# Layer-2 experts: two weight slots split during the attention, splits in two parts, nine shared tiles ahead of the routed ones

**Trace summary.** The page is one execution under the profiler, slowest core; times in us unless marked ns, Lnnn a source line. Parts: engine busy times, 40 slices in busy tenths (PEclk is TensorE's granted clock), DMA queues, the critical chain, the costliest instruction groups (busy, mean ns, idle before and its releaser), DMA issues. The chain is left out here.

```text
span 2404.2 us, 37425 instructions
## 1 busy us (share of the span) xinstructions
PE 2028.1 (84%) x12669; PEld 1710.4 (71%) x12676; DVE 1509.7 (63%) x3484; ACT 1113.8 (46%) x2445; POOL 905.5 (38%) x695
## 2 busy tenths in 40 slices
PE   5889855469999899999879988958997897996895
PEld 5788843257777677777658877757997897775784
DVE  6988878657888877777645115663443446665565
ACT  4777734446767677777511433312332232221442
POOL 5666523344454444545300000027224424211762
PEclk9999977679999999999989999958998998897898
DMA  5010000010000000000035001013222304310323
GB/s 186 14 60 15 6 1 0 23 63 5 10 5 10 23 5 10 5 10 1 1 126 196 0 15 38 9 75 121 73 76 106 108 26 118 128 48 35 100 86 145
DMA packets 52567, 125.21 MB, mean 52 GB/s; under 512 B 13028, under 2 KB 28525, under 8 KB 49078
## 3 DMA queue, kind: packets, MB, share of 16 engines
q1 hardware_dynamic: 35222, 95.02, 11.4%
q0 software_dynamic: 6816, 18.62, 2.4%
q10 hardware_dynamic: 10368, 9.44, 1.3%
HBM read 99.59 MB, written 23.48 MB: 51 GB/s over the span
## 5 line engine op out<-in xcount | busy, mean ns | idle before, releaser
L999 POOL TENSOR_TENSOR c_probs<-c_probs,c_rsums 128x1024 f32<-128x1024 f32 x128 | 242.3, 1894 | 259.4 <-DVE c_rsums L1085 259.4
L1089 DVE TENSOR_TENSOR c_probsT<-bank,c_probsT 128x1024 fp32r<-128x1024 f32 x128 | 156.0, 1219 | 137.9 <-ACT c_probsT L1205 137.7
L116 POOL TENSOR_TENSOR rstd<-var,minus_half 128x2 f32<-128x2 f32 (+2 forms) x44 | 39.0, 885 | 482.3 <-DVE var L104 482.3
L1200 ACT ACTIVATE c_probs<-bank,c_negmax 128x512 f32<-128x512 f32 x256 | 174.5, 685 | 45.1 <-DVE c_negmax L1081 44.4
L1205 ACT ACTIVATE c_probsT<-bank 128x1024 fp32r<-128x1024 f32 x128 | 131.4, 1026 | 83.0 <-PE bank L1339 83.0
L401 POOL TENSOR_TENSOR a_probs<-a_probs,a_rsums 128x1024 f32<-128x1024 f32 x64 | 121.8, 1904 | 116.6 <-DVE a_rsums L472 116.6
L1081 DVE TENSOR_REDUCE c_negmax<-bank 128x2 f32<-128x1024 f32 x128 | 156.0, 1218 | 3.3 <-PE bank L1330 1.4
L1339 PE MATMUL bank<-ident,c_probs 128*128 128x128 f32 x1024 | 136.5, 277 | 15.3 <-POOL c_probs L999 8.1
L1354 PE MATMUL bank<-c_probsT,c_v 128*128 128x256 f32 x1024 | 141.2, 291 | 9.7 <-DVE c_probsT L1089 3.9
L1354 PEld LDWEIGHTS bank<-c_probsT,c_v 128*128 128x128 f32 x1024 | 129.3, 193 | 20.2 <-issue 11.9
L1339 PEld LDWEIGHTS bank<-ident,c_probs 128*128 128x128 f32 x1024 | 114.2, 142 | 32.6 <-issue 20.0
(11 more groups left out here) (491 smaller groups left out, 6061.0 us busy)
## 6 DMA issues: line engine op xcount, KB each, us to landing
f_w_stage<-in_L_w SPq DMA_DIRECT2D x9, 2176.0 KB, 7.7
d_pieces<-in_L_tw SPq DMA_DIRECT2D x32, 512.0 KB, 4.6
h_w_stage<-in_L_w SPq DMA_DIRECT2D x8, 1024.0 KB, 6.8
x_sorted<-zero SPq DMA_DIRECT2D x1, 4864.0 KB, 21.1
y_sorted<-f_y ACTq DMA_DIRECT2D x38, 128.0 KB, 1.7
f_xs<-x_sorted ACTq DMA_DIRECT2D x34, 128.0 KB, 2.0
c_w_stage<-in_L_w SPq DMA_DIRECT2D x8, 512.0 KB, 4.4
c_ctxT<-in_ctxT SPq DMA_DIRECT2D x16, 256.0 KB, 2.8
```

What stands on the lines that cost most here:

```text
L999: pool.tensor_tensor(probs[:, U % NB], probs[:, U % NB], rsums[:, U % 4].unsqueeze(2).to_broadcast([P, 2, SK]), ALU.mult)\
L1089: dve.tensor_tensor(probsT[:, :, 1, U % TPB], turned_p, probsT[:, :, 0, U % TPB].bitcast(F32), ALU.subtract)\
L1200: act.activation(probs[:, U % NB, par], s_p[U % 2][:, par], ACT.Exp, bias=negmax[:, U % 4, par:par + 1], accum_out=sums[:, U % 4, par:par ...
```

**Timings so far.**

| what | before |
| --- | --- |
| busy share of the span: TensorE, VectorE, ScalarE, GpSimd | 84%, 63%, 46%, 38% |
| mean granted TensorE clock, share of full speed | 0.92 |
| layer-2 attention, last X written, to expert stage, first norm | 1572.06 us, 1574.88 us |
| last matmul of the expert stage starts | 2024.5 us |
| load of one expert's weights, 2176 KB, issue to landing | 7.7 us |
| ScalarE copy 128 x 1024 (another stage) | 1026 ns |
| VectorE tensor_tensor 128 x 1024 (another stage) | 1219 ns |

**Reference program.**

```python
x = x + _L2_xattn_ref(_layernorm(x), ctx_1024, ctx_1024, ...)   # one head, softmax, sigmoid gate
x = x + _L2_ffn_ref(_layernorm(x), sg, su, sd, rg, ru, rd, wr, rb)

def _expert(h, g, u, d):                       # H = 256, I = 704
    return silu(h @ g.T) * (h @ u.T) @ d.T
def _L2_ffn_ref(x, sg, su, sd, rg, ru, rd, wr, rb):
    logits = x @ wr.T + rb                     # 7 routed experts
    scores, idx = top_k(softmax(logits), 2)
    w = scores / scores.sum(), put at idx
    out = _expert(x, sg, su, sd)               # the shared expert, for every token
    for e in range(7):
        out = out + w[..., e:e + 1] * _expert(x, rg[e], ru[e], rd[e])
    return out
```

**Change tried.** The block that loads and splits weights is opened around both the attention and the expert stage. The shared expert's weights and those of expert 0 are loaded in the attention; ScalarE makes the high parts there and VectorE the low parts, half a slot per pair of batches. The loops of SyncE, VectorE and ScalarE over the pairs are unrolled. In the expert stage GpSimd's split of each later expert has two parts, the in-projection columns (2816 of 4352) as soon as the in-projections of the expert two before are over, the down-projection columns after its last down projection. Norms go in groups of four tiles instead of eight; the first in-projection of the shared expert stands ahead of the router's products on TensorE and the second one behind them; nine shared tiles run ahead of the routed ones and seven behind. The code for the other, unused kind of expert layer goes.

```diff
-            with sp.Fori(0, B // 2) as i:
+            for i in range(B // 2):
                 for a in range(2):
                     sp.wait_ge(ctx_used[a], i + 1)
-                    sp.dma_start(ctxT[:, a], d["ctxT"][:, bass.ds((2 * i + a) * KD, KD), :]).then_inc(ctx_loaded[a], 16)
+                    sp.dma_start(ctxT[:, a], d["ctxT"][:, (2 * i + a) * KD:(2 * i + a + 1) * KD, :]).then_inc(ctx_loaded[a], 16)
+                if i % 2 == 0:
+                    load_expert(sp, ex, d, i // 2)
 
...
+                low_early(dve, ex, i)
                 for a in range(2):
...
                     keep_k(i + 1)
+                    high_early(act, ex, i + 1)
 
             keep_k(0)
-            with act.Fori(0, B // 2 - 1) as i:
+            high_early(act, ex, 0)
+            for i in range(B // 2 - 1):
                 do_pair(i, last=False)
...
+def layer2_weights(nc, sh, ctx):
+    ex = Shared()
+    ex.w_stage = ctx.enter_context(nc.sbuf_tensor("f_w_stage", [P, W2], F32))
+    ex.w_split = ctx.enter_context(nc.sbuf_tensor("f_w_split", [P, SLOTS2, 2, W2], F32R))
+    ex.w_loaded, ex.w_high, ex.w_low, ex.w_taken, ex.w_in_ready, ex.w_ready = semaphores(
+        nc, ctx, "f", "w_loaded w_high w_low w_taken w_in_ready w_ready")
+    return ex
+
+
+def load_expert(sp, ex, d, s):
+    if s:
+        sp.wait_ge(ex.w_ready, s)
+    sp.dma_start(ex.w_stage[:], d["L2_w"][:, (s - 1) % NE, 0:W2]).then_inc(ex.w_loaded, 16)
+
+
+def early_part(i):
+    return i // 2, slice(i % 2 * (W2 // 2), (i % 2 + 1) * (W2 // 2))
+
+
+def high_early(act, ex, i):
+    s, cols = early_part(i)
+    act.wait_ge(ex.w_loaded, 16 * s + 16)
+    act.activation(ex.w_split[:, s, 0, cols], ex.w_stage[:, cols], ACT.Copy).then_inc(ex.w_high, 1)
+
+
+def low_early(dve, ex, i):
+    s, cols = early_part(i)
+    dve.wait_ge(ex.w_high, i + 1)
+    dve.tensor_tensor(ex.w_split[:, s, 1, cols], ex.w_stage[:, cols], ex.w_split[:, s, 0, cols].bitcast(F32), ALU.subtract)\
+       .then_inc(ex.w_low, 1)
+    if i % 2:
+        dve.wait_ge(ex.w_low, i + 1)
+        dve.sem_inc(ex.w_in_ready, 1)
+        dve.sem_inc(ex.w_ready, 1)
...
-        OWN, LAST = (7, 9) if gated else (0, 0)
+        OWN, LAST = 9, 7
+        LN, NG = 4, NT // 4
...
+        xnT_p = [bank[5], bank[6]], [bank[3], bank[4]]
+        EXP_AT, WEIGH_AT = 2, 4
...
+            load_expert(sp, ex, d, 2)
...
             def split(s):
                 pool.wait_ge(w_loaded, 16 * s + 16)
-                if gated and s == SLOTS:
+                k, e = s % SLOTS2, s - SLOTS2 - 1
+                if s == SLOTS2:
+                    pool.wait_ge(in_ps, N_IN * OWN)
+                else:
+                    pool.wait_ge(in_ps, pool.value_load(in_ends[0:1, e:e + 1], min_val=N_IN * (OWN + 1), max_val=N_IN * (OWN + TILES)))
+                pool.sem_inc(w_taken, 1)
+                pool.tensor_copy(w_split[:, k, 0, 0:WIN], w_stage[:, 0:WIN]).then_inc(w_high, 1)
+                pool.wait_ge(w_high, 2 * s + 1)
+                pool.tensor_tensor(w_split[:, k, 1, 0:WIN], w_stage[:, 0:WIN], w_split[:, k, 0, 0:WIN].bitcast(F32), ALU.subtract)\
+                    .then_inc(w_in_ready, 1)
+                if s == SLOTS2:
                     pool.wait_ge(down_ps, OWN)
-                elif s >= SLOTS:
-                    e = s - SLOTS - (1 if gated else 0)
+                else:
                     pool.wait_ge(down_ps, pool.value_load(ends[0:1, e:e + 1], min_val=OWN + 1, max_val=OWN + TILES))
                 pool.sem_inc(w_taken, 1)
-                k = s % SLOTS
-                pool.tensor_copy(w_split[:, k, 0], w_stage[:]).then_inc(w_high, 1)
-                pool.wait_ge(w_high, s + 1)
-                pool.tensor_tensor(w_split[:, k, 1], w_stage[:], w_split[:, k, 0].bitcast(F32), ALU.subtract).then_inc(w_ready, 1)
-
-            pool.wait_ge(xn_ready, NT // GROUP)
-            split(0)
-            if not gated:
-                split(1)
+                pool.tensor_copy(w_split[:, k, 0, WIN:W2], w_stage[:, WIN:W2]).then_inc(w_high, 1)
+                pool.wait_ge(w_high, 2 * s + 2)
+                pool.tensor_tensor(w_split[:, k, 1, WIN:W2], w_stage[:, WIN:W2], w_split[:, k, 0, WIN:W2].bitcast(F32),
+                                   ALU.subtract).then_inc(w_ready, 1)
+
+            pool.wait_ge(xn_ready, NG)
...
+            def normalize(g):
+                at = g % 2 * LN
+                dve.wait_ge(rstd_ready, g + 1)
+                for t in range(LN):
+                    ins = dve.tensor_scalar(xn[:, g * LN + t], x_tile(sh, g * LN + t), sh.mv[:, at + t, 0:1], sh.rstd[:, at + t:at + t + 1],
+                                            ALU.subtract, ALU.mult)
+                ins.then_inc(xn_ready, 1)
+
+            def low_xnT(g):
+                for c in range(KD):
+                    cols = slice(g * LN * P, (g + 1) * LN * P)
+                    dve.wait_ge(xnT_high, g * KD + c + 1)
+                    dve.tensor_tensor(xnT[:, 1, c, cols], xnT_p[g % 2][c], xnT[:, 0, c, cols].bitcast(F32), ALU.subtract).then_inc(xnT_kept, 1)
...
+                dve.tensor_scalar(in_ends[:], ends_f[:], float(N_IN), float(N_IN * OWN), ALU.mult, ALU.add)
...
+            statistics(0)
+            statistics(1)
+            normalize(0)
+            low_xnT(0)
+            statistics(2)
+            normalize(1)
+            split_router()
+            low_xnT(1)
+            statistics(3)
+            normalize(2)
+            low_xnT(2)
+            normalize(3)
             masks()
+            gate(0)
+            low_xnT(3)
             choose()
+            gate(1)
             route()
-            weigh()
-            if not gated:
-                for e in range(NE):
-                    dve.wait_ge(b1_ps, e + 1)
-                    dve.tensor_copy(b1_rows[:, e], bank[e % 4][:]).then_inc(b1_ready, 1)
-                biases()
-            for n in range(-3, ALL):
+            low_hT(0)
+            for n in range(ALL):
+                if n == WEIGH_AT:
+                    weigh()
                 if routed(n + 3):
                     low_xT(n + 3)
-                if 0 <= n + 2 < ALL:
-                    (gate if gated else add_b1)(n + 2)
-                if 0 <= n + 1 < ALL:
+                if n + 2 < ALL:
+                    gate(n + 2)
+                if n + 1 < ALL:
                     low_hT(n + 1)
-                if gated and n >= 0:
-                    take_y(n)
-                if gated and n in COMBINE_AT:
+                take_y(n)
...
+            high_xnT(0)
+            high_xnT(1)
+            nonlinear(0)
+            high_xnT(2)
+            high_xnT(3)
+            nonlinear(1)
+            high_hT(0)
+            for n in range(ALL):
+                if n == EXP_AT:
+                    act.wait_ge(top_ready, 1)
+                    act.activation(rw2[:], dl[:], ACT.Exp).then_inc(exp_ready, 1)
...
+            def turn_tokens(g):
+                pe.wait_ge(xn_ready, g + 1)
+                for c in range(KD):
+                    if g >= 2:
+                        pe.wait_ge(xnT_kept, (g - 2) * KD + c + 1)
+                    for t in range(LN):
+                        ins = pe.transpose(xnT_p[g % 2][c][:, t * P:(t + 1) * P], xn[:, g * LN + t, c * P:(c + 1) * P], sh.ident[:])
+                    ins.then_inc(xnT_ps, 1)
+
+            def router(g):
+                if g == 0:
+                    pe.wait_ge(wr_ready, 1)
+                pe.wait_ge(xnT_kept, (g + 1) * KD)
+                for t in range(g * LN, (g + 1) * LN):
+                    ins = product(pe, logits_p[:, t * 2 * NE:(t + 1) * 2 * NE],
+                                  [xnT[:, hl, c, t * P:(t + 1) * P] for c in range(KD) for hl in range(2)],
+                                  [wr_split[:, c].rearrange("p a e -> p (a e)") for c in range(KD) for hl in range(2)])
+                if g == NG - 1:
+                    ins.then_inc(logits_ps, 1)
...
+                    pe.wait_ge(w_in_ready, e + 2)
...
+                if routed(n):
+                    pe.wait_ge(w_ready, expert[n] + 2)
+                elif n == OWN + TILES:
+                    pe.wait_ge(w_ready, SEQ)
...
+            turn_tokens(0)
+            turn_tokens(1)
+            project_in(0)
+            turn_tokens(2)
+            router(0)
+            router(1)
+            turn_tokens(3)
+            router(2)
+            router(3)
+            project_in(1)
+            turn_h(0)
+            ranks()
+            for n in range(ALL):
                 if routed(n + 3):
                     turn_x(n + 3)
-                if 0 <= n + 2 < ALL and not (gated and n + 2 == 0):
+                if n + 2 < ALL:
                     project_in(n + 2)
-                if 0 <= n + 1 < ALL:
+                if n + 1 < ALL:
                     turn_h(n + 1)
-                if n >= 0:
-                    project_out(n)
+                project_out(n)
```

More of the change, by code:

```diff
@@ L41 @@
 SLOTS3 = 4
+W2 = 2 * KD * I2 + -(-I2 // P) * D
+SLOTS2 = 2
 PAIR = 2 * TPB
```

(168 more changed lines are left out.)

147 lines of the change are left out of this document (22 added, 125 removed).

**Effect.** The edit saved 1.5% of the run time.

The changed kernel took 2374.01 us (median of 4 runs, 2372.06 to 2375.43) beside 2409.01 us: ratio 0.9853, 95% interval 0.9836 to 0.987. Timed again on another occasion it took 2376.44 us beside 2403.7 us: 0.9877 (0.9861 to 0.9894). The profiled execution took 2373.66 us, its span is 2371.9 us.

The account below looks back on a forecast made before the run. TensorE was taken to set the pace in the layer-2 expert loop, about 6.6 us a tile. Terms -24 - 3 - 4 + 5 = -26 us of 2408.5 gave 2383 us predicted, range 2371 to 2396.

Parts of the forecast that it names:

- the one named first: Layer-2 expert loop: TensorE waits where an expert's weights are split only after the last down projection two experts back, -24 us.
- The four terms of the sum: Whole kernel: stalls -24, routed loop with the front -3, tail -4, attention +5, together -26 us of 2408.5.
- The waits for split weights: Layer-2 expert loop: splitting the in-projection part sooner should remove both stalls, worth 15 + 8.5 us; -24 us.
- The front: Start of expert stage: first expert's split goes out of the way, two extra tiles in front counted; -3 us net.
- the router's chain: Front of expert stage: norms, turning, 64 router products, choice; hardly shortens, scatters start at about 1622 again.
- The tail: End of expert stage: gathers outlast seven shared tiles, so two tiles fewer give back about 4 us instead of 13.
- The attention: Layer-2 attention: four ScalarE copies and four VectorE subtractions, 2.2 and 2.6 us each, fall mostly into waits; +5 us.
- The sentence on the other side: Attention's softmax chain takes all eight early parts (19 us) and first weight load (8 us), front gains nothing: about 2415; slower 0.04.

**Why the prediction was right.**

The change was forecast 26 us faster, for 2383 us with a range of 2371 to 2396; it measured 35 us faster (2374.01 us beside 2409.01), and 27 us faster on a second occasion (2376.44 beside 2403.7). The main cause is the one named first: splitting each later expert's weights in two parts takes away TensorE's wait behind the experts with two and three tiles. With that edit alone on the kernel before, it took 2377.83 us, a ratio of 0.9872 (0.9856 to 0.9889); with that edit alone taken back from the changed kernel, it took 2391.28 us and TensorE stood before the in-projections of two experts again, 13.38 us before the first of them and 20.2 us in all. The four terms of the sum:

- **The waits for split weights, forecast -24 us.** Right. The stretch from the first to the last routed in-projection is 275.5 us with the split in one piece and 250.5 to 250.6 us in all six traces with the split in two parts: 24.9 us, of which 20.2 us are the two waits themselves. The kernel before took 278.1 us there; its other 2.6 us were not in the forecast. They are a slower pace of the matmuls (6.77 us a tile against 6.69), which was not in the changed kernel with the one-piece split either, so it is not the two-part split's doing; why that one trace was slower stays open.
- **The front, forecast -3 us net.** Right in the main, with one reading off: the first routed in-projection comes 96.8 us into the stage instead of 101.2, so 4.4 us sooner, with two more shared tiles ahead of it. As forecast, the router's chain sets it: the first shared down projection starts 9 us earlier (1625.8 us), and then TensorE waits 7.18 us for the sorted rows (8 us forecast). But the chain, which the forecast had hardly shortened, did shorten: the first scatter starts at 1623.74 us (1622.02 before) in a stage that itself starts 4.7 us later, so 3.0 us sooner after the stage's start. That is the larger part of the 4.4 us. Without the early slots and the new front (norms in fours, the shared expert's first in-projection ahead of the router's products), but with the split in two parts, the routed tiles start at 99.7 us with seven shared tiles first and at 101.3 us with nine, and with nine TensorE does not wait for sorted rows. With the early slots and the new front they start at 96.3 us with seven and at 96.2 and 96.8 us with nine. So the two together bring the routed tiles 3.4 us forward, and with them two more tiles in front cost 0.5 us at most instead of 1.6. No run took the early slots and the new front apart, so which of the two does it is not shown.
- **The tail, forecast -4 us instead of 13.** Right: from the first gather to the start of the last addition it took 50.5 us and takes 45.3, because the gathers, not the seven shared tiles, now end it: VectorE waits 6.24 us for the last gathered rows. With five shared tiles first and eleven last the tail was 63.5 us and the time 2390.98 us beside 2376.44; with seven first and nine last the tail was 50.3 us. That shows both branches of this: the first two tiles moved back cost 5 us, the next two their full 13.
- **The attention, forecast +5 us for eight parts that fall mostly into waits.** This is the step whose reason was wrong. The parts themselves cost nothing that shows: the attention took 136.0 to 136.7 us in three traces without them and 136.3 and 136.4 us in two with them. VectorE's wait ahead of the softmax maximum is 3.81 us without its part and still 1.59 us with it, and TensorE's wait for the probabilities is 1.84 us in both. In the other three traces with the early parts, both of the changed kernel among these, the attention took 138.1 to 139.0 us, because TensorE ran at the half clock for a while in the first three pairs of batches and for less of the last one (last section): 5.1 us more and 3.0 us less in the first trace of the changed kernel. Whether the early parts bring that about is not settled. So the +5 us, measured at +2.5, came near by luck: they were forecast for copies and subtractions outside the waits, and what was measured is mostly the clock.

Without the slower pace the four measured terms come to -24.9 - 4.4 - 5.2 + 2.5 = -32.0 us, where -26 was forecast: each came out 0.9 to 2.5 us better. With the slower pace, in the first pair of traces, the sum is -24.9 - 2.6 - 4.4 - 5.2 + 2.5 = -34.6 us; the unchanged code, 2.3 us longer in the trace after, makes it -32.3, the difference of the spans (2404.2 and 2371.9).

The sentence on the other side (slower, 2415 us, if all early parts and the first weight load land on the softmax chain) did not come true: the first early part waited 0.41 us for its load in the first trace and at most 1.20 us in the others. Nor does the figure follow from the forecast's own terms: with all 27 us on the chain, nothing from the front and the other two terms kept, they give 2408.5 + 27 - 24 - 4 = 2407.5 us.

One thing stays open. By the stage's traces the early slots and the new front together are worth 4.7 us and nine shared tiles first instead of seven 4.4 us. The times do not show either: the kernel before with only the two-part split and nine shared tiles first took 2373.05 us, the changed kernel with seven shared tiles first 2374.0 us, both as fast as the whole change. The attention's clock and the unchanged rest of the program differed by as much between these traces.

**What to carry to other kernels.**

When a double-buffered slot is refilled as a whole, look which of its parts is needed first and which is free first: here one piece had to wait for the last reader of the slot, although two thirds of it were free two tiles earlier and needed two tiles earlier, and only the experts with few tiles paid. A group of tiles that can run at either end belongs where an engine waits for something else, and its worth in each place ends where that other thing (here the sorted rows in front, the gathers behind) becomes the longer one. A gain of 5 us in one stage of a 2400 us program is read from that stage's stretches, over several traces; the rest of the program moved by up to 9.7 us on its own.

**What the runs showed of the hardware that was not expected.**

TensorE's clock fell to the half level in one kernel and not in another behind the same waits. Timeline of TensorE, second pair of the attention, in the kernel before and in the changed one:

```profile
1498.80 0.66 PE L123 MATMUL bank<-ident,e_probs 128*128 128x128 f32 x4 [1.84 <-DVE e_probs L1666]
...
1500.14 3.62 PE L131 MATMUL bank<-e_ctxT,e_wk 128*128 128x256 f32 x16
```

```profile
1503.15 0.66 PE L125 MATMUL bank<-ident,e_probs 128*128 128x128 f32 x4 [1.84 <-DVE e_probs L1671]
...
1504.56 5.23 PE L133 MATMUL bank<-e_ctxT,e_wk 128*128 128x256 f32 x16
```

VectorE around the same softmax, in the same two kernels, with the early part in the second:

```profile
1495.27 0.69 DVE L1657 TENSOR_REDUCE e_negmax<-bank 128x2 f32<-128x512 f32 x1 [3.81 <-PE bank L131]
```

```profile
1495.60 2.42 DVE L1835 TENSOR_TENSOR f_w_split<-f_w_stage,f_w_split 128x2176 fp32r<-128x2176 f32 x1
...
1499.62 0.69 DVE L1662 TENSOR_REDUCE e_negmax<-bank 128x2 f32<-128x512 f32 x1 [1.59 <-PE bank L133]
```

The same 16 products take 3.62 us in one and 5.23 us in the other, after equal waits of 1.84 us; in the stretch from 1500 to 1520 us the granted clock is 1.00 in the first and 0.91 in the second, so part of it ran at 1.2 GHz instead of 2.4. That is nearly the whole 1.7 us by which a pair is longer. The changed kernel with seven shared tiles first, with identical attention code, took 3.62 us there. The Trainium skill, page "TensorE: Matmul & The Clock Gate", section "Part 1: The HAM clock gate (the "warmup" mystery)", says that the number of slow matmuls at a kernel's start differs from run to run of one kernel; the traces here agree as far as one code shows both in the middle of a kernel (29.0 and 30.65 us a pair), but each trace kept to one of the two in its three pairs, except one without early parts that had a single long pair.

The last pair, which has no keys of a next pair to compute, goes the other way. Timeline of TensorE behind its softmax, in the kernel before and then in the changed one:

```profile
1558.07 3.72 PE L131 MATMUL bank<-e_probsT,e_v 128*128 128x256 f32 x16
1564.58 6.71 PE L131 MATMUL bank<-e_wo,e_att 128*128 128x256 f32 x16 [2.80 <-DVE e_att L1673]
```

```profile
1565.79 5.41 PE L133 MATMUL bank<-e_probsT,e_v 128*128 128x256 f32 x16
1572.31 3.72 PE L133 MATMUL bank<-e_wo,e_att 128*128 128x256 f32 x16 [1.11 <-DVE e_att L1678]
```

From the start of these rows to the end of the last products it took 13.2 us in the kernel before and 10.2 us in the changed one, so 3.0 of the 5.1 us came back there.

A small VectorE instruction can be held until a GpSimd one ends. In the kernel before, and then in the changed one, where GpSimd has no split at that moment:

```profile
1596.02 9.39 POOL L1928 TENSOR_TENSOR f_w_split<-f_w_stage,f_w_split 128x4352 fp32r<-128x4352 f32 x1
...
1596.93 8.52 DVE L1997 CAST f_iota_t<-f_iota_i 128x38 f32<-128x38 int32 x1
```

```profile
1602.35 0.18 DVE L2025 CAST f_iota_t<-f_iota_i 128x38 f32<-128x38 int32 x1
```

The cast of 38 elements took 8.52 us and ended at 1605.45, when GpSimd's 9.39 us subtraction that had begun at 1596.02 ended (1605.41); without one it took 0.18 us. In the kernel before with only the two-part split, where GpSimd's instructions are shorter, so is the hold:

```profile
1598.57 6.13 POOL L1928 TENSOR_TENSOR f_w_split<-f_w_stage,f_w_split 128x2816 fp32r<-128x2816 f32 x1
...
1600.76 3.99 DVE L2007 CAST f_iota_t<-f_iota_i 128x38 f32<-128x38 int32 x1
```

The cast ended at 1604.75, GpSimd's subtraction at 1604.70. Not every VectorE instruction is held: one on 128x512 elements that began at 1596.32 in the kernel before, beside the same GpSimd subtraction, took 0.69 us. The hold cost nothing here, because the router's products ran on TensorE meanwhile and VectorE still waited 4.59 us for them afterwards. The Trainium skill, page "GPSIMD Engine Reference", section "1. Specifications", lists the SBUF interfaces of GpSimd as shared with VectorE, with contention for VectorE instructions in a two-port mode or with two SBUF inputs; the ends agree with contention, and no run here shows in which mode the cast, which has one input, ran.
